# Output stores in quarters, and one path for all token slabs, in an eight-core S4 and mixture-of-LoRA kernel

**Profile.** The page is one execution under the profiler, slowest core; times in us unless marked ns, Lnnn a source line. Parts: engine busy times, 40 slices in busy tenths (PEclk is TensorE's granted clock), DMA queues, the critical chain, the costliest instruction groups (busy, mean ns, idle before and its releaser), DMA issues.

```text
span 1472.0 us, 13265 instructions; the slowest of 8 cores (1462.2 to 1472.0 us)
## 1 busy us (share of the span) xinstructions
PE 1003.3 (68%) x3837; PEld 396.0 (27%) x3837; DVE 456.2 (31%) x954; ACT 194.1 (13%) x402; POOL 178.8 (12%) x221
## 2 busy tenths in 40 slices
PE   1655347667776778434487688768769709997995
PEld 0133132112221222111223233323324304443442
DVE  2022116337346359204232222132220003432332
ACT  1300023332423432000100100010010000000000
POOL 6600000440631624000000000000000000000000
PEclk9755557878878889768678778788879859999998
DMA  7300008647729319996000200020033274777786
GB/s 136 118 0 0 7 1 296 226 136 235 258 79 299 98 61 215 216 194 204 0 0 0 115 0 1 0 115 0 0 64 51 80 180 183 245 254 228 272 271 229
DMA packets 25520, 186.59 MB, mean 127 GB/s; under 512 B 7592, under 2 KB 8361, under 8 KB 12522
## 3 DMA queue, kind: packets, MB, share of 16 engines
q1 hardware_dynamic: 9274, 84.52, 16.3%
q0 software_dynamic: 12720, 34.11, 13.4%
q10 hardware_dynamic: 3456, 67.11, 12.3%
HBM read 119.15 MB, written 83.89 MB: 138 GB/s over the span
## 4 chain that ended last, share of the span: by engine, by line
PE 38%; DMA 27%; DVE 11%; issue 9%; POOL 5%; another core or an unknown queue 5%; ACT 4%; DVEq 1%; ACTq 0%; POOLq 0%; SPq 0%
PE psA L1016 13%; DMA XF<-xsp_f 13%; DMA xsp_b<-U 6%; POOL sqs L272 3%; DMA Bt_hi<-bt_in 3%; PE psA L1108 3%; PE ps L823 3%; PE psA L980 2%; PE psX L870 2%; DVE sqs L817 2%; DMA U<-u_in 2%; PE psA L711 2%; PE ps L277 1%; DVE cvt L727 1%
## 5 line engine op out<-in xcount | busy, mean ns | idle before, releaser
L1016 PE MATMUL psA<-X,At_sb 128*128 128x512 bf16 x896 | 219.3, 408 | 0.0
L1108 PE MATMUL psA<-htl_b,Bt_hi 128*128 128x512 bf16 x512 | 136.0, 388 | 42.2 <-DMA Bt_hi<-bt_in 42.2
L1115 DVE SCALAR_TENSOR_TENSOR XF<-psA,XF 128x512 f32<-128x512 f32 x128 | 88.0, 691 | 201.8 <-PE psA L1108 110.7
L1108 PE MATMUL psA<-htl_a,Bt_lo 128*128 128x512 bf16 x512 | 135.7, 389 | 17.6 <-DVE XF L1115 17.5
L272 POOL TENSOR_TENSOR sqs<-ubf 128x512 bf16<-128x512 bf16 x128 | 131.0, 1055 | 45.3 <-PE ps L277 30.2
L1016 PEld LDWEIGHTS psA<-X,At_sb 128*128 128x128 bf16 x896 | 91.8, 104 | 120.4 <-issue 31.6
L264 PE MATMUL ps<-ubf,sumw 128*128 128x512 bf16 x128 | 61.7, 482 | 60.6 <-ACT ubf L259 60.6
L711 PE MATMUL psA<-ln1w,cm_T 128*128 128x512 bf16 x320 | 97.9, 406 | 0.0
L732 DVE TENSOR_TENSOR U<-U,cvt 128x512 f32<-128x512 f32 x128 | 89.9, 702 | 13.7 <-DVE cvt L727 0.5
L259 ACT CAST ubf<-U 128x512 bf16<-128x512 f32 x128 | 73.1, 615 | 149.9 <-DVE U L732 46.2
L277 PE MATMUL ps<-sqs,sumw 128*128 128x512 bf16 x128 | 59.1, 461 | 48.1 <-POOL sqs L272 47.6
(11 more groups left out here) (236 smaller groups left out, 712.8 us busy)
## 6 DMA issues: line engine op xcount, KB each, us to landing
U<-u_in SPq DMA_DIRECT2D x16, 2048.0 KB, 8.4
xsp_f<-U ACTq DMA_DIRECT2D x16, 2048.0 KB, 11.0
XF<-xsp_f SPq DMA_DIRECT2D x32, 1024.0 KB, 5.7
y_out<-XF ACTq DMA_DIRECT2D x8, 4096.0 KB, 16.4
xsp_b<-U POOLq DMA_DIRECT2D x16, 1024.0 KB, 12.5
X<-xsp_b SPq DMA_DIRECT2D x3, 4096.0 KB, 12.2
At_sb<-at_in POOLq DMA_DIRECT2D x32, 256.0 KB, 41.9
X<-xsp_b SPq DMA_DIRECT2D x2, 2048.0 KB, 10.9
```

What stands on the lines that cost most here:

```text
L1016: P.op("tensor", lambda e, kr=kr, db=db, pb=pb, xb=xb: e.matmul(psA.ap()[:, pb * 512:(pb + 1) * 512], At_sb.ap()[:, db * 1024 + kr * 128:d ...
L1108: P.op("tensor", lambda e, d=d, kbo=kbo, kb=kb, pb=pb, s1=s1, bt=bt: e.matmul(psA.ap()[:, pb * 512:(pb + 1) * 512], bt.ap()[:, kbo * DM + ...
L1115: P.op("vector", lambda e, dd=dd, pb=pb, xf=xf: e.scalar_tensor_tensor(xf.ap()[:, dd * 512:(dd + 1) * 512], psA.ap()[:, pb * 512:(pb + 1) ...
```

**Starting point.**

| | before |
|---|---|
| median of 2 runs | 1483.43 us (1477.84 to 1489.03) |
| profiled execution, its own time | 1473.62 us |
| its span, slowest core | 1472.0 us (cores 1462.2 to 1472.0) |
| granted TensorE clock of the cores | 0.798 to 0.809 |
| PE / DVE / ACT / POOL busy | 68% / 31% / 13% / 12% |
| XF loads, median from issue to landing | 5.7 us for 1 MB |
| y_out stores, median from issue to landing | 16.4 us for 4 MB |

**Task.**

```python
# layer 0, first half: S4 convolution along the last axis (4096), on the layer norm of x
x = x + conv(layernorm(x), K) + D * layernorm(x)      # K from the S4 parameters
# second half: 64 experts of rank 16, the best 16 per token, on the layer norm of the new x
xf = layernorm(x)                                     # (16384, 4096)
scores = xf @ Wr.T                                    # (16384, 64)
top_vals, top_idx = top_k(scores, 16)
G = zeros.at[rows, top_idx].set(softmax(top_vals))
h = einsum('nd,krd->nkr', xf, A)                      # 64 * 16 = 1024 columns
x = x + einsum('nkr,kdr->nd', h * G[:, :, None], B) * 2.0
```

**Modification.** Stage 2 loses the block for slab 0, so that all slabs take the loop over eight `kr`. In stage 3 a tile is stored in four quarters on the same semaphore, each behind the four adds that fill it; waits on that semaphore count 64 a tile instead of 16.

```diff
-        kr_start = 0
-        if s == 0:
-            kr_start = 4
-            for kr in range(4):
-                if kr == 3:
-                    P.wait("tensor", "gq", gq_done[0])
-                for db in range(NBLK):
-                    P.op("tensor", lambda e, kr=kr, db=db, xb=xb: e.matmul(
-                        psA.ap()[:, kr * 512:(kr + 1) * 512],
...
-            for kr in range(4):
-                if kr >= 1:
-                    P.wait("tensor", "s_gp", kr)
...
-            for _ in range(8):
-                if nxt_steps:
-                    nxt_steps.pop(0)()
-
-        for kr in range(kr_start, 8):
+        for kr in range(8):
             pb = kr % 2
...
-            if s == 0 and kr == 4:
-                P.wait("tensor", "v_ht", 3)
             P.wait("tensor", "gq", gq_done[s])
...
                 elif kr == 5:
-                    if s == 0:
-                        P.wait("tensor", "v_ht", 4)
                     sx_r2 = emit_chain2(s + 1, nb2)
...
         if s2 >= 2:
-            P.wait("sync", "yd", 16 * (s2 - 1))
+            P.wait("sync", "yd", 64 * (s2 - 1))
...
-        dstap = bass.AP(y_out, s1 * 128 * (NBLK * F1) + g * 8192, [[NBLK * F1, 128], [1, 8192]])
-        P.wait("scalar", "v_y")
-        P.dma("scalar", lambda e, dstap=dstap, xf=xf: e.dma_start(out=dstap, in_=xf.ap()[:, :]), "yd")
-
-    P.wait("scalar", "yd", 16 * NS3)
-    P.wait("sync", "yd", 16 * NS3)
+        for q in range(4):
+            dstap = bass.AP(y_out, s1 * 128 * (NBLK * F1) + g * 8192 + q * 2048,
+                            [[NBLK * F1, 128], [1, 2048]])
+            P.wait("scalar", "v_y", 16 * s2 + 4 * (q + 1))
+            P.dma("scalar", lambda e, dstap=dstap, xf=xf, q=q: e.dma_start(
+                out=dstap, in_=xf.ap()[:, q * 2048:(q + 1) * 2048]), "yd")
+
+    P.wait("scalar", "yd", 64 * NS3)
+    P.wait("sync", "yd", 64 * NS3)
```

**Estimate beforehand.** The prediction took a chain of loads, not TensorE, to bound the last stage. Pace 24 plus tail 7 minus first slab 5 gave 26 us off, 1483 to 1457 us, range 1443 to 1474.

**Effect.** Run time went down by 1.7%.

The changed kernel took 1454.23 us (median of 11 runs) against 1480.29 us (median of 10 runs of the kernel before): a ratio of 0.983, 95% interval 0.9794 to 0.9867, which reaches across the line of 2%. The forecast was 1457 us. Each median is over all executions, and each ratio over the fast ones alone, against executions of the kernel before made beside them: in some executions of either kernel the cores of a die show a lower granted clock and take longer.

The account below looks back on a forecast made before the run.

Parts of the forecast that it names:

- the buffer comes free one short transfer behind the last add: Stage 3: with quarter stores, buffer free that early instead of 12 to 17 us behind; loads run ahead at TensorE's pace.
- the pace gain: Stage 3: the last add ends at 1434.2 instead of 1458.3, 24 us gained.
- the prediction's rate of 27.5 us a tile: Stage 3: TensorE's pace with nothing to wait for, against about 31.6 us a tile for the chain of loads.
- The tail: Behind stage 3's last add: a quarter store, taken as 5.3 us, replaces the full one at 12.2; 7 us gained.
- The common path for the first slab: Stage 2: the first slab loses its special path (124.2 us; the next slab, on the common path, 129.3); 5 us charged.
- The rival that small transfers hardly overlap: Stage 3: eight quarter transfers of 5.3 us make 42.4 us a tile, about 1546 us in all; slower was given 0.05.
- the prediction's warning that the transfers leave little room: Stage 3: 8.4 MB in 27.5 us need 305 GB/s, against 310 GB/s seen around the 16.91 us load.

**Why the time was right and the reason for the pace was not.**

**The main cause of the gain is the end of a traffic jam between one chain of loads and a store in bursts.** In the kernel before, each tile needed four 1 MB loads, issued one after another. On core 0 the one beside the 4 MB store took 15 to 18 us and the others 5 to 7, and on the eight cores the last five tiles, from the first load of the fourth to the last landing of the eighth, took 31.1 to 32.8 us each, against 27.6 us that TensorE needs. With the store cut into quarters that leave during the tile, no load of the last six tiles takes over 10.5 us, and on six of eight cores the stage's adds span 220.7 to 222.6 us in place of 237.2 to 245.3. That the chain of loads was the limit was shown from the other side: with the stores whole and at the tile's end as before, and only the four loads of a tile in flight together, the kernel took 1453.87 us, ratio 0.9843, and all eight cores ran at 27.6 us a tile.

**The step that failed: the buffer comes free one short transfer behind the last add, and so the loads run ahead.** The pace does not need the early release. With the quarter stores kept, and the loads held until 15.5 us behind a tile's last add, the kernel still took 1452.43 us, ratio 0.9838; and the kernel with four loads in flight kept the late release too. The trace of the kernel before could have told it: on core 0, after the first store, the chain of waits has loads only, each issued when the one before it landed. The buffer of the fifth tile was free at 1312.6 us, when the store of the third tile out of it had landed, and its first load went out at 1320.5, when the last load of the fourth tile had landed at 1320.4.

**What the early release did give is a head start, once.** In the changed kernel the loads of the last five tiles, waits for a store included, took 28.2 to 32.2 us a tile over the eight cores, still more than TensorE's 27.6. On core 0 (28.6 us, one load right behind the other) a lead hides the difference: the last load of the third tile landed 13.4 us before the add that needs it, that of the eighth tile 5.9 us before. In the kernel before the lead was 4.7 us at the third tile. On core 5, the slowest of the profiled execution (1460.7 us, where the median is 1454.23), the chain is hardly faster than it was (32.2 us a tile against 32.6), and the lead was used up by the sixth tile. There the adds took 9.2 us less, 6.4 of it because the third tile's first load left 35.2 us behind the first add and not 41.6. So on that core the early release counted, as the prediction has it, but once and not in each tile. No run has the early release with the old bursts, so what it is worth alone stays open.

**The early start of the stores was needed, as long as the loads go one after another.** With the same quarters all issued at the tile's end the kernel took 1475.65 us, ratio 0.9979: a load beside that burst still took 9 to 14 us. Shorter rows alone do little.

**The size of the pace gain, said to be 24 us, held on most cores only.** On core 0 the adds of the stage took 221.5 us in place of 245.3, which is 24 us, and the prediction's rate of 27.5 us a tile was met (27.6) on six cores. On cores 3 and 5 the adds took 226.9 and 233.1 us. The metric is the slowest core. The whole is 25 us (0.017 of 1480); taking the measured tail and slab from it, as 25 - 9.5 + 3.6, leaves about 19 us for the pace, an estimate.

**The tail, said to be 7 us, was mis-sized a little.** With the last tile alone in quarters the kernel took 1471.13 us, ratio 0.9936, which is 9.5 us; the time from the last add to the end fell from 12.5 to 13.8 us to 5.0 to 7.8. In the changed kernel it was 5.2 to 10.5 us, and 9.9 on the slowest core: the last quarter took 4.7 us there, not 5.3, but it left 4.9 us behind the last add, when the quarter before it had landed.

**The common path for the first slab, charged with 5 us, cost 3.6.** Alone it gave 1480.88 us, ratio 1.0024. In the traces the slab went from 124.2 to 127.7 us, the slowest cores compared. In the chain, the five matmul groups up to the scores took 39.0 us (8.57 + 7.47 + 7.02 + 8.41 + 7.53) instead of 36.6 (8.42 + 3 x 7.01 + 7.19): four pauses for squares between them where there had been one. Three of the four groups behind a pause are clearly slower than 7.01 us, one (7.02) is not; that the pauses are the reason is read from these rows and was not tested.

**The rival that small transfers hardly overlap (1546 us) did not come.** Quarter loads and stores ran side by side, at 290 GB/s on core 0. But the prediction's warning that the transfers leave little room shows on core 5: 269 GB/s, loads of 8 us, and TensorE idle for 7.4 of 175 us.

The sum of 24 + 7 - 5 came out as about 19 + 9.5 - 3.6. The errors, -5, +2.5 and +1.4 us, nearly cancel, which is luck, and 1457 us forecast against 1454.23 measured is right for a sum whose largest term had the wrong mechanism.

**What to carry to other kernels.**

Where a stream of transfers is issued one after another, add up the chain itself before blaming what frees the buffers: if each load leaves just when the one before it lands, faster or overlapping loads change the pace, and an earlier release only moves the start of the chain. A store of a whole tile at the tile's end hurts twice, once as a burst that holds up one load of the chain, and once as the tail of the program. Here several loads in flight gave the pace back on all eight cores, a store spread over the tile on six; the spread store also cut the tail. Both together were not run.

**What the runs showed of the hardware that was not expected.**

In stage 3, over the eight cores, a 1 MB load took 4.5 to 7.1 us with no store of its own core in flight (kernel before, half of them under 4.9), and 4.7 to 10.5 us beside quarter stores one at a time (the changed kernel, about 7 on core 0 and 8 on core 5). The longest load of a tile took mostly 9 to 14 us beside four quarter stores issued together, and mostly 12 to 18 us beside one 4 MB store of 32 KB rows. Four loads in flight together had all landed 13.6 us after the first was issued (1253.7 to 1267.3 us on core 0), where four in a chain take some 21 us without any store (four of 5.3 us).

The Trainium skill, page "DMA: Bandwidth & Descriptors", section "Anatomy of one DMA — SWDGE (gpsimd) path", fits a transfer as 2.0 us and its bytes at 436 GB/s. An estimate by that page is 4.4 us for one such load and 17.6 us for four in a chain, of which 8 us are the fixed part, four times over. The trace agrees in kind, with 4.5 us at the least for one load, though these loads were issued on another path than the page's fit. With the fixed part paid once for all four, the estimate is 11.6 us, under the 13.6 measured; whether loads in flight together share it was not tested.

The loads that were held back ran better than those let go early: with the late release all eight cores kept 27.6 us a tile and tails of 5.1 to 5.6 us, while the changed kernel left two cores behind. With it the four loads of a tile took 26.5 to 27.7 us, mean of the last six tiles on each core, against 26.9 to 31.3 in the changed kernel, so the hold changed more than the release of the buffer. The ratios, 0.9838 and 0.983, don't tell the two kernels apart, and why the late release suits the slow cores stays open.
